# Reordering the head of a two-layer graph network, with half of the first block's splits on GpSimd

**Profiler page.** The page is one execution under the profiler, slowest core; times in us unless marked ns, Lnnn a source line. Parts: engine busy times, 40 slices in busy tenths (PEclk is TensorE's granted clock), DMA queues, the critical chain, the costliest instruction groups (busy, mean ns, idle before and its releaser), DMA issues.

```text
span 1167.4 us, 14968 instructions
## 1 busy us (share of the span) xinstructions
PE 1159.2 (99%) x5375; PEld 964.6 (83%) x5375; DVE 995.2 (85%) x935; ACT 627.2 (54%) x844; POOL 61.7 (5%) x109
## 2 busy tenths in 40 slices
PE   8999999999999999999999999999999999999998
PEld 7888888888888888888888888888888888888887
DVE  8988978878887788888989889887999989989987
ACT  5556656556565643354445544545676666566331
POOL 2000000000000000000000000000000000000000
PEclk9999999999999999999999999999999999999999
DMA  7679989888898869898999998989999999998550
GB/s 288 221 254 323 312 317 331 298 319 292 323 324 312 313 214 311 313 318 318 304 337 301 325 317 314 336 297 358 395 371 373 368 375 357 357 388 313 213 185 36
DMA packets 101160, 359.63 MB, mean 308 GB/s; under 512 B 11168, under 2 KB 12000, under 8 KB 101088
## 3 DMA queue, kind: packets, MB, share of 16 engines
q1 hardware_dynamic: 88032, 312.78, 74.9%
q0 software_dynamic: 12768, 45.65, 10.8%
q10 hardware_dynamic: 288, 0.26, 0.1%
HBM read 303.04 MB, written 55.61 MB: 307 GB/s over the span
## 4 chain that ended last, share of the span: by engine, by line
PE 96%; DVE 2%; issue 0%; ACT 0%; DMA 0%; SPq 0%; DVEq 0%
PE main L1298 31%; PE main L1300 31%; PE main L1299 31%; PE made L1298 1%; PE made L1300 1%; PE made L1299 1%; PE made L1387 1%; DVE stats L878 1%; DVE lo L874 0%; PE turned L1325 0%; DMA x_all<-x_rows 0%; DVE h_head L872 0%; DVE x_all L914 0%; DVE mv L886 0%; DVE g_lo L874 0%
## 5 line engine op out<-in xcount | busy, mean ns | idle before, releaser
L1300 PE MATMUL main<-lo,g_hi 128*128 128x512 f32 x1280 | 498.3, 389 | 0.0
L1298 PE MATMUL main<-hi,g_hi 128*128 128x512 f32 x1196 | 468.1, 391 | 0.5 <-DVE lo L874 0.5
L1299 PE MATMUL main<-hi,g_lo 128*128 128x512 f32 x1196 | 465.5, 389 | 0.0
L767 ACT ACTIVATE hi<-raw 128x1024 fp32r<-128x1024 f32 x256 | 270.4, 1059 | 275.1 <-PE main L1300 221.3
L874 DVE TENSOR_TENSOR lo<-raw,hi 128x1024 fp32r<-128x1024 f32 x256 | 313.0, 1223 | 119.7 <-PE main L1300 117.0
L1300 PEld LDWEIGHTS main<-lo,g_hi 128*128 128x128 f32 x1280 | 240.2, 188 | 50.1
L1298 PEld LDWEIGHTS main<-hi,g_hi 128*128 128x128 f32 x1196 | 224.5, 188 | 48.2 <-issue 1.5
L1299 PEld LDWEIGHTS main<-hi,g_lo 128*128 128x128 f32 x1196 | 224.6, 188 | 45.2
L950 DVE SCALAR_TENSOR_TENSOR acc<-raw,acc 128x1024 f32<-128x1024 f32 x120 | 146.7, 1223 | 0.8
L1298 PE MATMUL main<-hi_last,g_hi 128*128 128x512 f32 x336 | 130.9, 390 | 0.0
L1299 PE MATMUL main<-hi_last,g_lo 128*128 128x512 f32 x336 | 130.7, 389 | 0.0
(11 more groups left out here) (169 smaller groups left out, 1128.3 us busy)
## 6 DMA issues: line engine op xcount, KB each, us to landing
raw<-adj_t SPq DMA_DIRECT2D x280, 512.0 KB, 5.9
rows_late<-adj_rows SPq DMA_DIRECT2D x64, 512.0 KB, 8.6
inc_mem<-made SPq DMA_DIRECT2D x46, 512.0 KB, 6.6
nat<-adj_rows SPq DMA_DIRECT2D x32, 512.0 KB, 5.9
xblk<-adj_rows SPq DMA_DIRECT2D x32, 512.0 KB, 6.1
h_old<-h_mem POOLq DMA_DIRECT2D x28, 512.0 KB, 7.2
raw_first<-inc_mem SPq DMA_DIRECT2D x22, 512.0 KB, 6.4
raw_first<-adj_t SPq DMA_DIRECT2D x22, 512.0 KB, 6.3
```

The lines of the kernel that those rows point to most:

```text
L767: nc.scalar.activation(hi_at(n), raw_at(n), ACT.Copy).then_inc(hi_ready, 1)
L1298: nc.tensor.matmul(dest, stationary[HI], moving[HI], start=start, stop=False)
L1299: nc.tensor.matmul(dest, stationary[LO], moving[HI], start=False, stop=False)
L1300: return nc.tensor.matmul(dest, stationary[HI], moving[LO], start=False, stop=stop)
```

**Old kernel.**

- time, median of 3 runs: 1169.19 us (1169.1 to 1170.7)
- profiled execution, time: 1169.21 us
- its span: 1167.4 us
- TensorE (PE) busy: 1159.2 us (99%)
- VectorE (DVE) busy: 995.2 us (85%)
- ScalarE (ACT) busy: 627.2 us (54%)
- GpSimd (POOL) busy: 61.7 us (5%)
- granted TensorE clock: 1.00

**Computes.**

```python
def _gc_layer(x, adj, W):
    support = adj @ x
    h = jnp.concatenate([x, support], axis=1)
    return h @ W
...
# _L0_gnn_ref: two such layers with relu
h = jax.nn.relu(_gc_layer(x, adj, W1))
h = jax.nn.relu(_gc_layer(h, adj, W2))
...
# _L1_gnn_ref
head = mask.astype(incidence_m.dtype)            # mask = incidence_m > 0
head = head / jnp.maximum(jnp.sqrt(jnp.sum(head * head, axis=-1, keepdims=True)), EPS)
inc = incidence_m + head
edge_fea = inc @ cur
edge_degree = jnp.sum(inc, axis=-1, keepdims=True)
return edge_fea / edge_degree
...
# reference
h = jnp.maximum(_layernorm(x, axis=-1), 0.0)
x = x + _L0_gnn_ref(h, adj, L0_gnn_W1, L0_gnn_W2)
h = jnp.maximum(_layernorm(x, axis=-1), 0.0)
x = x + _L1_gnn_ref(h, adj)
```

**Change tried.** VectorE, not GpSimd, makes the low part of the first weight. GpSimd makes the low part of chunks 1, 3, 5, ... 15 of the head; a chunk's low part now also waits for the low part of the chunk before it. Tile 2 of block 0 is scaled by ScalarE. The LayerNorm of blocks 2 and 3 is no longer done together: block 2 has its own, earlier, block 3 another. The sums of blocks 4 and 5 move from b = 2 to b = 3, those of blocks 6 and 7 stay at b = 4. The counts of chunks are put off, and made up for at b = 6, b = 7 and the end of the head.

```diff
-SCALED = {0: (1, 2, 3), 1: (1, 3), 2: (1, 3)}
+SCALED = {0: (1, 3), 1: (1, 3), 2: (1, 3)}
...
+        def ln_of(b):
+            return b + 1 if b < 4 else b // 2 + 3
+        def pool_splits(n):
+            return n < NC and n % 2 == 1
...
# GpSimd
-            split_w(0)
...
-            for n in range(1, 4):
-                split_w(n)
+            def split_chunk(n):
+                if n >= LO_RING:
+                    pool.wait_ge(chunk_done, n - LO_RING + 1)
+                pool.wait_ge(hi_ready, n + 1)
+                pool.wait_ge(lo_ready, n)
+                nc.gpsimd.tensor_tensor(lo_at(n), raw_at(n), hi_at(n).bitcast(f32), ALU.subtract).then_inc(lo_ready, 1)
+
+            split_w(1)
+            for n in range(NC):
+                if pool_splits(n):
+                    split_chunk(n)
+                if n == 1:
+                    split_w(2)
+            split_w(3)
...
# ScalarE
-            split_chunk(0)
             for t in range(IT):
                 tile_h(1, t)
+            split_chunk(0)
             split_chunk(1)
-            ln_root(3, TWO)
+            ln_root(3, ONE)
             head_g(1)
             head_norm(2)
             split_w(2)
-            for b in range(2, NB):
+            head_h(2)
+            split_chunk(2)
+            ln_root(4, OTHER)
+            split_chunk(3)
+            head_norm(3)
+            head_g(2)
+            for b in range(3, NB):
                 head_h(b)
-                if b + 1 < NB:
+                if 4 <= b < NB - 1:
                     head_norm(b + 1)
                 for c in head_chunks(b - 1):
                     split_chunk(c)
-                if b % 2 == 0 and b + 2 < NB:
-                    ln_root(b // 2 + 3, TWO)
+                if b in (3, 4):
+                    ln_root(b + 2, TWO)
+                if b == 3:
+                    head_norm(4)
                 head_g(b)
...
# VectorE
+            def split_w_first():
+                dve.wait_ge(w_hi_ready, 1)
+                place = w_of[W_ORDER[0][1]]
+                lo_of(place[LO], w_raw[0], place[HI]).then_inc(w_lo_ready, 1)
...
             scale_x(0)
-            dve.wait_ge(x_loaded[0], 16)
-            ln_sums([x_all[:, 1, 0, :]], IT)
+            split_w_first()
             for t in range(IT):
                 tile_h(0, t)
-            ln_stats(ln_sums([x_all[:, 1, t, :] for t in range(1, IT)], IT + 1), 2, OTHER)
+            dve.wait_ge(x_loaded[0], 16)
+            ln_stats(head_sums(1), 2, OTHER)
+            dve.wait_ge(x_loaded[1], 16)
+            ln_sums([x_all[:, 2, 0, :]])
             ln_rstd(2, OTHER)
             scale_x(1)
             head_g(0)
-            dve.wait_ge(x_loaded[1], 16)
-            ln_sums([x_all[:, 2, 0, :]])
             for t in range(IT):
                 tile_h(1, t)
-            ln_sums([x_all[:, 2, t, :] for t in range(1, IT)], 1)
-            ln_stats(head_sums(3), 3, TWO)
+            ln_stats(ln_sums([x_all[:, 2, t, :] for t in range(1, IT)], 1), 3, ONE)
             split_chunk(0)
-            dve.wait_ge(normed, normed_before(2))
-            ln_rstd(3, TWO)
+            dve.wait_ge(normed, normed_before(1))
+            ln_rstd(3, ONE)
             scale_x(2)
             split_chunk(1)
-            count_chunk(0)
+            ln_stats(head_sums(3), 4, OTHER)
             head_g(1)
             head_h(2)
-            count_chunk(1)
-            for b in range(2, NB):
...
+            dve.wait_ge(normed, normed_before(2))
+            ln_rstd(4, OTHER)
+            split_chunk(2)
+            split_chunk(3)
+            count_chunk(0)
+            head_g(2)
+            counted = 1
+            for b in range(3, NB):
+                head_h(b)
+                first_chunk, second_chunk = head_chunks(b - 1)
+                if b == 3:
+                    dve.wait_ge(x_loaded[2], 16)
+                    head_sums(4)
+                    ln_stats(head_sums(5), 5, TWO)
+                    count_chunk(1)
+                    dve.wait_ge(normed, normed_before(4))
+                    ln_rstd(5, TWO)
+                split_chunk(first_chunk)
+                count_chunk(counted + (b == 3))
+                if b == 4:
+                    dve.wait_ge(x_loaded[3], 16)
+                    head_sums(6)
+                    ln_stats(head_sums(7), 6, TWO)
+                split_chunk(second_chunk)
+                count_chunk(counted + 1 + (b == 3))
+                if b == 4:
+                    dve.wait_ge(normed, normed_before(6))
+                    ln_rstd(6, TWO)
+                counted += 2 + (b == 3)
+                if b >= NB - 2:
+                    count_chunk(counted)
+                    counted += 1
+                head_g(b)
...
```

More of the change, by code:

```diff
@@ L48 @@
 X_LOADS = NB // 2
-LN_HEAD = 1 + X_LOADS
+LN_HEAD = 2 + X_LOADS
 HEAD_RING = 4
@@ L511, in split_w @@
                 place = W_ORDER[n][1]
+                pool.wait_ge(w_lo_ready, n)
                 pool.wait_ge(w_hi_ready, n + 1)
@@ L650, in head_norm @@
             def head_norm(b):
-                act.wait_ge(rstd_ready, b // 2 + 2 if b else 1)
+                act.wait_ge(rstd_ready, ln_of(b))
                 for t in range(IT):
@@ L909, in scale_x @@
             def scale_x(b):
-                dve.wait_ge(rstd_ready, b // 2 + 2 if b else 1)
+                dve.wait_ge(rstd_ready, ln_of(b))
                 for t in SCALED[b]:
@@ L934, in split_chunk @@
             def split_chunk(n):
+                if pool_splits(n):
+                    return
                 if n >= LO_RING:
@@ L937, in split_chunk @@
                 dve.wait_ge(hi_ready, n + 1)
+                if 0 < n <= NC:
+                    dve.wait_ge(lo_ready, n)
                 lo_of(lo_at(n), raw_at(n), hi_at(n)).then_inc(lo_ready, 1)
@@ L1146, in degrees @@
                 nc.vector.reciprocal(rdeg[:, group], col_a[:, group]).then_inc(cols_step, 1)
-            def head_chunk(c):
-                count_chunk(c)
-                split_chunk(c)
+            def split_w_first():
+                dve.wait_ge(w_hi_ready, 1)
+                place = w_of[W_ORDER[0][1]]
+                lo_of(place[LO], w_raw[0], place[HI]).then_inc(w_lo_ready, 1)
             nc.vector.memset(lo[:, 0, 0:BW].bitcast(f32), 0.0).then_inc(nothing_ready, 1)
@@ L1198, in _ @@
                 head_g(b)
             for c in head_chunks(NB - 1):
-                head_chunk(c)
+                split_chunk(c)
+                count_chunk(counted)
+                counted += 1
+            while counted < NC:
+                count_chunk(counted)
+                counted += 1
             fold(0)
```

**After the run.** Change in run time: +0.47%.

The changed kernel takes 1174.32 us (median of 6 runs, 1173.69 to 1176.33) against 1169.14 us before: ratio 1.0047, interval 1.0037 to 1.0057. It is slower by 5.2 us. The profiled execution took 1175.91 us (span 1174.1 us), so its trace holds about 1.6 us more than a median run.

A forecast was written before the change was run, and what follows sets the result against it. Only TensorE's lost time in the head could be won, a ceiling of about 4 us. Gains of 0.6 at the start and about 2 by block 2, minus 1 to 1.5, gave about 1.6 us net: 1167.6 us, range 1165.7 to 1169.9.

The forecast's parts named there:

- each chunk that GpSimd takes frees 1.22 us of VectorE: Head: each chunk split moved to GpSimd frees 1.22 us of VectorE; chunks 1, 3 and 5 are in time to matter.
- its rival: Head: GpSimd's splits slow VectorE, late counts delay loads, TensorE starves around 45 to 60 us; about 1172 us, slower chance 0.12.
- nothing of the change acts there: From 50 us on: TensorE is busy without a gap, so only its lost time in the head can be won.
- 2.6 us or more for a chunk: Head: estimated time of GpSimd's split of one chunk, from 1.30 us for 512 columns.
- Early enough: Head: at 2.6 us or more for a chunk, GpSimd's low parts are still ready early enough.
- 0.6 us at the start: Start: first weight product 0.6 us earlier, with two scalings, GpSimd quiet and the weight's split on VectorE.
- about 2 us by block 2: Block 2: its norm alone no longer waits for block 3's sums, gap of 1.18 us goes, turn nearly 2 us earlier.
- minus 1 to 1.5 us: Blocks 4 and 5: given back as their sums move behind block 3's h; block 4's turn waits about 1 us for the norm.

**Why the prediction was wrong.**

The forecast was 1167.6 us, inside 0.2% of before and slightly faster; measured were 1174.3 us, 5.2 us slower and above its range (1165.7 to 1169.9).

**Main cause.** GpSimd's subtractions hold VectorE, and cost it more time than they take off it. While GpSimd subtracts a chunk (2.40 us), an operation of VectorE that reads two tensors from SBUF stands still, even one of four columns: 2.24 us in place of 0.16 us. Between 14 and 100 us, 17 counts of positive entries averaged 1.812 us instead of 1.218 us, 10.1 us in all, and a step of block 2's norm lost 2.1 us. GpSimd's splits of two weights held one small operation and the fold of the counts (0.4 and 1.0 us). VectorE was held for over 13 us, 12.2 of them by the chunk splits, to be spared eight splits of 1.22 us, 9.8 us. With all splits back on VectorE, everything else of the change in place, the kernel took 1168.99 us: GpSimd's splits cost 5.3 us. With subtractions of GpSimd that nobody needs, beside a VectorE that did all its own splits, it took 1181.49 us, 12.5 us more, so the hold costs without any late result. Of late results the changed kernel's trace shows one wait, 0.41 us of TensorE for chunk 15; VectorE never waited for GpSimd's low parts. The Trainium skill says in GPSIMD Engine Reference, 1. Specifications, that GpSimd's SBUF interfaces are shared with VectorE and that instructions with two SBUF inputs or in a two-port mode contend. The trace agrees: counts and splits (two SBUF inputs) were held, the LayerNorm sums (2.70 us for eight, alone and beside GpSimd) and the low part of g (one input in PSUM, 1.23 us) were not. Some operations with one tensor from SBUF were held as well: a count of the first chunk (one tensor and a constant) took 2.89 us beside GpSimd's idle subtraction, 0.69 us alone.

**The step that failed: "each chunk that GpSimd takes frees 1.22 us of VectorE".** That is the gross sum, and the forecast's sum has no term for what GpSimd's splits cost: the hold was put at nothing. The net is 1.22 us less the hold, up to 2.0 us (a count beside GpSimd took 3.24 us at most), so a chunk can cost VectorE 0.8 us. It was already to be read before: three scalings took 2.01 us beside a GpSimd split, two alone 0.74 us. The prediction used these rows for the start and for its rival, but not in the sum.

**A second step failed: from 50 us on "nothing of the change acts there".** Five of GpSimd's eight splits ran after 50 us (52.05 to 91.64 us), with the counts that were put off beside them. The trace of the changed kernel was 1.6 us behind the kernel before at block 5's weight product, 59 us into the kernel before, and 6.7 us at the end: 5.1 us of the loss came later.

**GpSimd's own pace, 2.6 us or more for a chunk, was nearly right.** A split took 2.40 us undisturbed, 3.05 us on average. That is 1.97 times VectorE's 1.22 us; the Trainium skill, GPSIMD Engine Reference, 3.1 Elementwise — side-by-side cycle accounting, measured a ratio of 1.96. "Early enough" held for six chunks. At the end of the head it failed: TensorE waited 0.41 us for chunk 15's low part, and then for chunk 16, which VectorE split only after two counts (4.55 us in place of 2.54) and the fold (1.66 us). With chunks 13 and 15 back on VectorE the kernel took 1170.53 us, so 3.8 of the 5.3 us come from the last two splits. At the head's end VectorE has no idle time left to take a hold up, as the second block of rows begins with its own splits and counts: in the kernel before, its longest idle time from 84 to 104 us is 0.46 us, against 1.82 and 2.32 us at 73 and 82 us.

**The order of work: right in direction, missized in what it gives back.** Forecast were 0.6 us at the start, about 2 us by block 2, minus 1 to 1.5 us; these make 1.1 to 1.6 us, and the forecast took the upper end. Without GpSimd's chunk splits the first weight product came 0.82 us earlier, of which 0.27 us was an earlier load of x and so chance, the turn (transposing) of block 2 2.13 us and the product of block 3 3.37 us earlier. Of that, 1.59 us went at block 4, whose norm came late because its sums had moved behind block 3's h, and 1.34 us at block 5, where the sums of blocks 6 and 7 stand ahead of its g and h. What is left is 0.3 us in the trace and nothing that can be measured (ratio 0.9999, 0.9989 to 1.0008). The give-back was 2.9 us and not 1 to 1.5. In the changed kernel the turn of block 2 was not earlier at all (0.12 us late): GpSimd's first split held the norm just ahead of it for 2.1 us.

**The way in which it could end slower, given as 1172 us, named the right mechanism** (GpSimd's splits slow VectorE) and joined it to a wrong one, late counts that starve the loads around 45 to 60 us. The counts are as late in the run without GpSimd's splits, which lost nothing by them; and 4.6 of the 6.7 us that the changed kernel's trace lost lay after 86 us (that execution was 1.6 us above the median).

**What stays open.** The last weight's split stands behind chunk 15 on GpSimd, and the load queue waits for it; moved ahead, the kernel took 1173.79 us against 1174.32, within the intervals. In the profiled execution of the changed kernel a wait of 1.63 us came from it, as much as that execution took above the median. The part of this wait in an ordinary run was not settled.

**What to carry to other kernels.**

Work handed to GpSimd is not taken off VectorE if VectorE meanwhile has operations with two SBUF operands: price a handed-over operation as what it frees minus what it holds, and look in the trace for an overlap of the two engines before you trust either duration. What stands beside it decides: the same eight splits cost 5.3 us with counts beside them and 3.4 us in an order that put one-input and PSUM operations there, or idle time. And a lead won early in a chain is only a lead until the next wait; follow it to the end of the stage before you book it.

**What was not expected of the hardware.**

- The hold is total and does not spare a small operation: 128x4 elements waited 2.08 us (2.24 less 0.16) until GpSimd's whole instruction had ended. It works both ways: GpSimd's split took 3.2 us in place of 2.40 us where VectorE's count was under way when it began.
- A count of 0.69 us (one tensor input and a constant) took 2.89 us beside an idle subtraction of GpSimd, so having one tensor input alone doesn't protect; the LayerNorm sums, also with one SBUF input, were not held. The count with one input runs at nearly twice the pace of a two-input operation of the same columns (0.69 against 1.22 us). The section of the Trainium skill named above (GPSIMD Engine Reference, 1. Specifications) lists instructions in a two-port mode beside those with two SBUF inputs, and this row fits that.
- Eight GpSimd subtractions with no consumer, 25.1 us of an engine that has nothing else to do then, cost the kernel 12.5 us.
